# A decoder layer on eight cores: second batch's keys sent before the first maxima, and work re-placed around the first scores product

**Trace summary.** The page is one execution under the profiler, slowest core; times in us unless marked ns, Lnnn a source line. Parts: engine busy times, 40 slices in busy tenths (PEclk is TensorE's granted clock), DMA queues, the critical chain, the costliest instruction groups (busy, mean ns, idle before and its releaser), DMA issues.

```text
span 129.8 us, 2589 instructions; the slowest of 8 cores (126.9 to 129.8 us)
## 1 busy us (share of the span) xinstructions
PE 114.5 (88%) x866; PEld 92.1 (71%) x866; DVE 86.5 (67%) x369; ACT 67.4 (52%) x136; POOL 62.0 (48%) x85
## 2 busy tenths in 40 slices
PE   7997979878479699499999999998996997999991
PEld 2366868768458378377775877866776997899991
DVE  0346747998757983945668868666169789464952
ACT  3006991353546762225478676457544783439710
POOL 8656999385933798647005600018716087600000
PEclk9999999999999999855999999999999999999999
DMA  2999981004992019340512040000040000000202
GB/s 71 219 264 260 305 218 48 3 19 116 180 139 38 0 28 182 43 121 1 162 47 80 1 130 38 1 1 0 6 163 0 0 5 0 0 0 0 86 0 81
DMA packets 8012, 9.91 MB, mean 76 GB/s; under 512 B 1152, under 2 KB 6496, under 8 KB 8000
## 3 DMA queue, kind: packets, MB, share of 16 engines
q1 hardware_dynamic: 7728, 9.49, 29.4%
q10 hardware_dynamic: 272, 0.26, 0.6%
HBM read 6.02 MB, written 0.52 MB: 50 GB/s over the span
## 4 chain that ended last, share of the span: by engine, by line
PE 43%; DVE 19%; issue 16%; POOL 8%; ACT 5%; DMA 5%; SPq 1%; DVEq 0%; POOLq 0%
DVE scores_ps L1047 6%; PE pv_ps L1292 6%; PE scores_ps L1418 5%; PE scoresT_ps L1235 4%; PE work_ps L1251 4%; DVE maxima L1047 4%; PE scoresT_ps L1251 3%; PE work_ps L1226 3%; DMA kstack<-rope 3%; DMA raw_experts<-in_w 2%; PE scoresT_ps L1418 2%; PE work_ps L1418 2%; PE scores_ps L1235 2%; DVE kept L1091 2%; POOL qstack L527 2%
## 5 line engine op out<-in xcount | busy, mean ns | idle before, releaser
L1047 DVE CUSTOM_DVE_ANT_0 scores_ps<-scores_ps,maskN 128x256 f32<-128x256 f32 x64 | 25.5, 449 | 8.9 <-issue 8.6
L748 ACT ACTIVATE probs<-scoresT_ps 128x512 f32<-128x512 f32 x32 | 18.9, 597 | 15.5 <-PE scoresT_ps L1456 14.4
L1453 PE MATMUL scoresT_ps<-qstack,kstack 79*128 79x256 f32 (+1 forms) x64 | 19.6, 368 | 0.3 <-ACT probs L748 0.3
L1434 PE MATMUL scores_ps<-kstack,qstack 79*128 79x256 f32 (+1 forms) x64 | 16.7, 345 | 2.2 <-DVE maxima L1047 2.2
L1456 PE MATMUL scoresT_ps<-maskT,ident_b 128*128 128x256 bf16 x64 | 18.2, 303 | 0.0
L1292 PE MATMUL pv_ps<-const-bfloat16-1.0 128*128 128x512 bf16 x46 | 15.8, 466 | 0.8 <-PEq L1559 0.8
L1434 PEld LDWEIGHTS scores_ps<-kstack,qstack 79*128 79x128 f32 (+1 forms) x64 | 10.8, 208 | 5.8 <-DVE maxima L1047 3.2
L1453 PEld LDWEIGHTS scoresT_ps<-qstack,kstack 79*128 79x128 f32 (+1 forms) x64 | 13.7, 215 | 1.0 <-issue 0.4
L496 POOL TENSOR_TENSOR rs<-var,power_c 128x2 f32<-128x2 f32 x6 | 4.2, 700 | 18.5 <-DVE var L913 18.4
L1456 PEld LDWEIGHTS scoresT_ps<-maskT,ident_b 128*128 128x128 bf16 x64 | 6.6, 103 | 3.6 <-issue 0.6
L1047 DVE DVE_READ_ACCUMULATOR2_ANT maxima<- 128x1 f32 x64 | 9.0, 140 | 0.0
(11 more groups left out here) (299 smaller groups left out, 317.7 us busy)
## 6 DMA issues: line engine op xcount, KB each, us to landing
raw_experts<-in_w SPq DMA_DIRECT2D x4, 512.0 KB, 3.7
kstack<-rope SPq DMA_DIRECT2D x12, 128.0 KB, 3.5
probs<-in_weights SPq DMA_DIRECT2D x5, 256.0 KB, 7.4
qstack<-probs SPq DMA_DIRECT2D x6, 128.0 KB, 4.1
qstack<-rope SPq DMA_DIRECT2D x6, 128.0 KB, 2.9
xr<-in_x SPq DMA_DIRECT2D x2, 256.0 KB, 5.8
vals<-in_ctxT SPq DMA_DIRECT2D x2, 256.0 KB, 8.4
out_dram<-xr SPq DMA_DIRECT2D x4, 128.0 KB, 1.8
```

Of the source, the lines that this page charges most:

```text
L748: a.activation(probs[:, i % NPROBS], scoresT_ps[i % 2][:], ACT.Exp, scale=INV_SQRT_DK).then_inc(probs_ready, 1)
L1047: last = v.tensor_tensor_reduce(ps, ps, maskN[:, t], 1.0, LOWEST, ALU.add, ALU.max, maxima[:, b, t, h:h + 1])
L1434: last = t_.matmul(scores_ps[i % 2][:, t], qstack[0:STACK_END[b], b, h, t * P:(t + 1) * P], kstack[0:STACK_END[b], h, :], start=True, stop ...
L1453: t_.matmul(scoresT_ps[i % 2][:, t], kstack[0:STACK_END[b], h, t * P:(t + 1) * P], qstack[0:STACK_END[b], b, h, :], start=True, stop=False)
```

**Old kernel.**

| what | before |
|---|---|
| time, median of 3 runs | 133.3 us (132.49 to 134.22) |
| time of the profiled execution | 131.82 us |
| its span, slowest core | 129.8 us |
| spans of the eight cores | 129.8, 126.9, 127.4, 129.8, 129.8, 127.3, 126.9, 129.0 us |
| mean granted TensorE clock of each | 0.974, 1.0, 1.0, 0.972, 0.974, 1.0, 1.0, 0.987 |
| busy: PE / VectorE / ScalarE / GpSimd | 114.5 / 86.5 / 67.4 / 62.0 us |
| chain that ended last | PE 43%, DVE 19%, issue 16%, POOL 8%, ACT 5%, DMA 5% |

**Reference program.**

```python
x = x + _L0_attn_ref(_layernorm(x), Wq, Wk, Wv)          # softmax(q k^T / 16) v
x = x + _L0_xattn_ref(_layernorm(x), ctx, ctx, mask, wq, wk, wv, wo)
x = x + _L0_ffn_ref(_layernorm(x), w1, b1, w2, b2, centroids, w_route)

def _L0_xattn_ref(q, k, v, mask, wq, wk, wv, wo):
    query = apply_rope(heads(q @ wq.T)); key_ = apply_rope(heads(k @ wk.T)); value = heads(v @ wv.T)
    scores = query @ key_.T / sqrt(16)
    scores = where(mask == 0, -1e9, scores)
    return heads_joined(softmax(scores) @ value) @ wo.T
```

**Modification.** SyncE sends the second batch's stacked keys (`stack_keys(1, c)`) ahead of all maxima; before, they came behind the first group's. GpSimd splits the values' weight (`WV`) earlier, where it cleared the second half of the first batch's query stack, and clears that half where it split `WV`; the two waits on clears follow. GpSimd's last key remainder comes ahead of a layer norm's root. ScalarE rounds the first of the second batch's keys ahead of copying the values. The second batch's self-attention output goes from step 0 to step 1, with VectorE's work on it and the norm a step later too, and its transposes from step 4 to 5.

```diff
-DURING = {0: [("selfO", 1)], 2: [("values", 1)], 4: [("x2T", 1)], 7: [("queries", 1)],
+DURING = {1: [("selfO", 1)], 2: [("values", 1)], 5: [("x2T", 1)], 7: [("queries", 1)],
...
             def stack_queries(b, c):
-                sp.wait_ge(stacks_zeroed, 3 + 2 * b)
+                sp.wait_ge(stacks_zeroed, 2 + 2 * b + c)
...
+            for c in range(C):
+                stack_keys(1, c)
             for g in range(NGROUPS):
                 send_maxima(g)
-                if g == 0:
-                    for c in range(C):
-                        stack_keys(1, c)
...
             split_weight(WQ, 3)
-            zero_queries(0, 1)
+            split_weight(WV, 4)
             root(1, 0)
...
-            split_weight(WV, 4)
+            zero_queries(0, 1)
             mix_keys(1, 0)
...
             sum_keys(1, 1)
+            split_keys(1, 1)
             root(1, 1)
-            split_keys(1, 1)
...
             round_out("selfPT", 1)
+            round_keys(1, 0)
             copy_values(0)
-            for c in range(C):
-                round_keys(1, c)
+            round_keys(1, 1)
...
-            during = {2: [lambda: copy_values(1)], 3: [lambda: scale_rows(1, 1)], 4: [lambda: round_out("x2T", 1)],
+            during = {2: [lambda: copy_values(1)], 3: [lambda: scale_rows(1, 1)], 5: [lambda: round_out("x2T", 1)],
...
-            during = {0: [lambda: add_self_attention(1)], 1: [lambda: moments(1, 1)], 2: [lambda: normalise(1, 1)],
+            during = {1: [lambda: add_self_attention(1)], 2: [lambda: moments(1, 1)], 3: [lambda: normalise(1, 1)],
```

**Effect.** Change in run time: -4.3%.

The kernel takes 128.05 us (126.76 to 128.82, median of 4 runs) where the kernel before, on the same chip, took 133.39 us (132.49 to 134.22, 4 runs). The ratio is 0.957 with a 95% interval of 0.944 to 0.971: 5.3 us faster.

The account below looks back on a forecast made before the run. Until about 56 us a chain hopping between engines was taken as the bound, then a nearly full TensorE. Gains of 3.9 us less 0.9 gave 130.3 us; 0.7 us of clock made it 129.6 us, range 127.2 to 132.4.

Parts of the forecast that it names:

- First wait: TensorE idles 2.26 us before the values for GpSimd's weight split; splitting earlier brings the first scores an estimated 1.8 us earlier.
- the query transfers as the next limit: At the first scores: with the split early, they hang on query transfers issued until about 33 us.
- Second wait: VectorE stands 2.14 us for the second batch's keys, TensorE 1.76 us behind it; keys sent early are gone by about 45 us.
- 0.9 us charged: Self-attention output and norm a step later bring the queries' product nearer to VectorE's need; 0.9 us given back.
- the three terms: Gains from the two waits, 3.9 us in sum, less the 0.9 us charge for later steps: net 3.0 us.
- The clock: It falls to half around 55 to 62 us, behind the second wait; fewer gaps should return 0.7 us.
- The feared side: Later norm makes second-batch queries the last wait, early keys delay the first maxima's row; gains eaten, 134.2 us.

**Why the prediction was right.**

The change took the kernel from 133.4 to 128.05 us. The forecast was 129.6 us, faster, and its mechanism held: two waits went, and what was gained early was carried to the end. The main cause has two parts, the waits and TensorE's clock, and both come from the same two waits. On cores that kept the full clock in both traces the change brought 3.4 us, which is what the waits themselves cost; the other 1.9 us of the 5.3 are the clock's by what is left over. Variants of both kernels, run on a second chip where the kernel before took 134.79 us, show the two apart. Filling the waits with dummy products, with the waits left in place, brought 134.79 down to 130.95 us, 3.8 us (3.5 by the ratio of 0.974): that is the clock, which no longer fell behind them. Removing the waits as the change does, with the second batch's self-attention work at its old steps, gave 127.67 us, another 3.3 us, which agrees with the 3.4.

- **First wait: TensorE standing 2.26 us for GpSimd's split of the values' weight; forecast 1.8 us at the first scores.** On core 1, at full clock, it brought 1.1 us at the first scores and 1.4 us at the first maxima, and putting only this split back cost such cores 1.5 us. The term was over-sized. It was read from a first scores product at 38.26 us on core 0, whose clock had fallen behind this very wait: there the product came 11.7 us behind GpSimd's first sum of keys, on cores at full clock 10.5. And 0.80 us of the wait stayed, for ScalarE to copy the mask out of the bank that the values use. The prediction named the query transfers as the next limit, and they were: on core 1 the last of them was issued at 31.6 us and took 3.4 us to land, and TensorE, after standing 0.27 us for something that the profile does not name, began to load the first scores' weights at 35.05 us. This wait shows in every run with the early split and in none with the late one; the first maxima, which VectorE reached later, did not suffer by it.
- **Second wait: VectorE standing 2.14 us for the second batch's keys to be sent; forecast 2.1 us.** The size was right where the wait stood: VectorE's pairing gained 2.3 us more than the first maxima had. With the keys alone sent late again VectorE waited 2.0 to 2.1 us again, and cores at full clock ended 1.5 us later, so some of it does not reach the end. In the kernel before (core 0), the first half of those keys had its remainder by 40.8 us and went out only from 48.57 us, because SyncE's list had the first maxima's send ahead of it:

```profile
40.10 0.74 POOL L527 TENSOR_TENSOR rope<-rope 128x256 fp32r<-128x256 f32 x1 [3.02 <-ACT rope L685]
47.83 0.69 SPq L456 DMA_DIRECT2D qstack<-mrow  x1
```

The Trainium skill ("DMA: Bandwidth & Descriptors", in "Anatomy of one DMA — SWDGE (gpsimd) path") says that semaphore waits of a transfer happen on the engine that issues it, before dispatch. The traces agree, on SyncE's list: the three transfers that VectorE needed stood 7.7 us behind a wait that was not theirs.

- **0.9 us charged for moving the output, norm and transposes a step later.** This did not happen. VectorE went from the first maxima to the end of the eighth in 11.2 us before and after (core 1). Undoing the move made the pairing 0.8 us later, not earlier, and changed the end of cores at full clock by 0.2 us. The net of the three terms, 3.0 us, was near the measured 3.4 by luck in part: an over-sized gain and a charge that did not come worked against each other.
- **The clock: forecast 0.7 us.** This is the step that was mis-sized: 1.9 us are left over on the chip of the change, and the dummy products alone gave 3.8 us on the other. The prediction counted little because "the slowest core decides and other gaps stay", and it had seen a fall behind the second wait only, on core 3. In the same execution core 0 fell behind both waits. The slowest core is just where it counts: a wait brings the clock down on some cores, not on all, and with eight cores and several waits the slowest is likely to have several falls (argued from the next figures, not tested by itself). In three runs of the kernel before on the second chip (133.59, 134.67 and 134.79 us) the slowest core had a mean granted clock of 0.949 to 0.961 and a span of 131.5 to 132.7 us, while the fastest core had 1.0 and 125.9 to 126.4 us; at 0.987 for a core with one fall that would be three or four falls, an estimate. With the keys late, falls came only behind the keys' wait (five of eight cores); with the values late, in the early part only behind the values' wait (two of eight); with both filled, behind neither. These are one trace each.
- **The feared side: the early keys hold back the first maxima's row, or the queries become the new last wait.** Neither happened. On core 4 the keys were issued from 36.94 to 40.83 us, and the first maxima's row from 44.98 us, as soon as it was there; VectorE's pairing had no wait.

What stays open: why 0.5 us of the keys' wait is made up later on cores at full clock, and the small rest of 0.3 us between pairing and end. The changed kernel itself did not run on the second chip; the split into 3.8 and 3.3 us rests on its variant with the old placement, whose cores at full clock end within 0.2 us of it. The change's smaller moves, of ScalarE's rounding and GpSimd's last remainder of the keys, were not undone alone.

**What to carry to other kernels.**

Look at every core's clock beside its span before costing a wait of TensorE: here a wait ahead of dense products cost most of its own length and, on some cores, a fall of the clock as well, and the slowest core sets the time. A product read from a core whose clock had fallen is later than the wait alone makes it, so take rows from a core at full clock too. A transfer that is ready can stand behind an unrelated wait in the issuing engine's list, so compare when its data was ready with when it was issued. Where a wait can't be removed, try dummy products in it: here they were worth 3.8 us (2.4 to 4.5), about as much as removing both waits was worth on a core that kept its clock (3.4 us).

**What the runs showed of the hardware.**

The same wait, 2.07 us of TensorE standing on two cores of one execution (the changed kernel with its keys sent late again), was followed by a fall of the granted clock on one (mean 0.79 in the next 8 us, between the levels of 2.4 and 1.2 GHz) and by none on the other. A single fall mostly goes with a mean clock of about 0.987 over the span (core 3 of the kernel before, with one longer stretch, has 0.972). With the values' split late again it cost 1.5 us at VectorE's pairing of the second batch's queries, and 1.1 to 1.3 us at the end, against cores that did not fall. The Trainium skill ("TensorE: Matmul & The Clock Gate", section "What's actually happening") puts the clock this way: "the default state is throttled, and activity releases the throttle". The traces agree that activity is what counts: useless products in the same two waits kept the granted clock at 1.0 there on all eight cores. A later fall, at about 98 to 102 us (97 to 101 with the values late), showed on one or two cores in the kernel before, with the dummy products and with the values late, and neither the dummy products nor a part of the change was aimed at it. In three of the changed kernel's four runs the slowest core again had a mean clock of 0.986 or 0.987, and a span 2.2 to 3.7 us over the median of the cores at 1.0; no trace here shows where it fell in those runs.
